# A language-model tower on one core: a rebuilt mixer stage, weights in halves, statistics in the last quarter, and the first quarter's sums copied by ScalarE

### What is the reference?

```python
embs = weight[sequence]                                  # [16, 512, 64]
h = einsum('bsd,btd->bst', embs, embs) / sqrt(64)        # [16, 512, 512]
# mixer
u = layernorm(layernorm(h), gamma, beta)
gates = u @ W_in + b_in                                  # delta, b, c of 128 each
a, tc = sigmoid(delta), tanh(c)
h_t = (1 - a_t) * h_(t-1) + a_t * b_t;  y_t = h_t * tc_t # scan over the 512 tokens
h = h + y @ W_out + b_out + layernorm(h) @ W_skip + b_skip
# MLP, weights 2048 x 512 and 512 x 2048 quantized and dequantized in blocks of 64,
# best of 16 scales by squared error
z = maximum(layernorm(h) @ wq_fc.T, 0)
out = h + (z * z) @ wq_proj.T
```

### Which lines change?

- Mixer: the gather writes into one of two halves of emb3; the copy from emb_next goes, only the repeated first block is still copied. The seven steps of rsqrt on GpSimd become two adds on VectorE and one power on GpSimd. The product with tanh moves from GpSimd to VectorE; the rounding of lhs and y to bf16 moves from VectorE to GpSimd. One semaphore front_ready becomes three. The order of the work on each engine changes.
- Start: the first gate work waits for three of the loads; the arithmetic on the biases comes later, and the order of the rest of the prologue changes.
- Weights: multiply, change, add, transpose and split go by halves, each with its own semaphores; the second half is transposed one group later in the MLP.
- Statistics of the third layernorm leave the mixer. The residual is stored in h_dram, loaded again in the last quarter, and the statistics are taken there; the sums of the four quarters are collected without the scale, and a last step on VectorE scales them and adds the residual.
- First quarter: ScalarE copies the sums out of the banks into res; no residual is loaded or added then.

```diff
-SELECT_AT, SCALE_AT, CLIP_AT, WEIGHTS_AT = 4, 5, 6, 10
+SELECT_AT, SCALE_AT, CLIP_AT, WEIGHTS_AT = 4, 5, 6, (10, 14)
...
         # sync
+            sp.dma_start(gamma_sb[:], gamma).then_inc(wi_in, 16)
+            sp.dma_start(beta_sb[:], beta).then_inc(wi_in, 16)
+            sp.dma_start(wc[:, :, 0:GATES], w_in_v).then_inc(wi_in, 16)
+            sp.dma_start(wc[:, :, GATES:GATES + D], w_skip_v).then_inc(ws_in, 16)
...
+            def after_group(n, g, g_next, e, ph, turn):
...
+                if turn and ph == PHASES - 2:
+                    sp.wait_ge(err_ready, CHUNKS * NS)
+                    load_h(g_next, e)
...
+                if ph == 0 and not turn:
+                    sp.nop().then_inc(acc_in[e], 16)
+                else:
                     load_acc(g_next, e)
+                if ph == PHASES - 1:
+                    load_h(g_next, e)
...
         # gpsimd
-            def take_embeddings(p):
-
-                pool.wait_ge(emb_in, p * 2 * KT * 16 + 2 * KT * 16)
-                pool.tensor_tensor(emb3[:, :, 0:2, :], emb_next[:], one[:].unsqueeze(2).unsqueeze(3).to_broadcast([P, KT, 2, EMB]),
-                                   ALU.mult).then_inc(next_copied, 1)
...
+            def scale_embeddings(p, par):
+
+                pool.wait_ge(var2_ready, p + 1)
+                pool.tensor_tensor(r12[:], var2[:], neg_half[:], ALU.pow).then_inc(r12_ready, 1)
...
             def mixer_step(p, u, h, front, more):
+                for e in range(2):
+                    split_lhs(p, e)
                 if h == 1:
                     pool_scale(pool, u)
-                for e in range(2):
-                    low_lhs(p, e)
-                for e in range(2):
-                    multiply_y(p, e)
-                for e in range(2):
-                    low_y(p, e)
+                if more:
+                    pool.wait_ge(swap_ps, p + 1)
+                    pool.wait_ge(proj_ps, p + 1)
+                    pool.wait_ge(scaled_ready, 2 * p + 2)
+                    gather(p + 2, 0, h)
+                    gather(p + 2, 1, h)
+                if front:
+                    scale_embeddings(p + 1, 1 - h)
+                for e in range(2):
+                    split_y(p, e)
                 if h == 1:
-                    pool_multiply(pool, u)
-                    pool_change(pool, u)
-                if more:
-                    pool.wait_ge(emb3_ready, p + 2)
-                    gather(p + 2, 0)
-                if front:
-                    rsqrt_pair(p + 1)
-                    scale_embeddings(p + 1)
-                if h == 1:
-                    pool_weight(pool, u)
+                    for half in range(2):
+                        pool_multiply(pool, u, half)
+                        pool_change(pool, u, half)
+                        pool_weight(pool, u, half)
                     pool_bias(pool, u)
                 if more:
-                    gather(p + 2, 1)
-                    pool.wait_ge(swap_ps, p + 2)
-                    pool.wait_ge(scaled_ready, 2 * p + 4)
-                    take_embeddings(p + 2)
+                    repeat_first(p + 2, h)
...
         # tensor, mixer_step
-                pe.wait_ge(front_ready, p + 1)
+                pe.wait_ge(swap_sb, p + 1)
                 if front:
-                    mean(p + 1)
+                    mean(p + 1, 1 - h)
+                pe.wait_ge(proj_sb, p + 1)
+                pe.wait_ge(scaled_sb, p + 1)
...
                 residual(p, 0)
+                if front:
+                    pe.wait_ge(alpha_ready, 2 * p + 2)
+                    quadratic(p + 1)
                 pe.wait_ge(y_ready, 2 * p + 2)
-                if front:
-                    quadratic(p + 1)
                 for e in range(2):
                     transpose_rhs(p, e)
                 residual(p, 1)
                 if front:
+                    transpose_scaled(p + 1)
+                    swap(1 - h)
                     pe.wait_ge(bt_lo, 2 * p + 2)
-                    project()
-                    transpose_scaled(p + 1)
+                    project(1 - h)
...
         # scalar
+            def take_group(n, pair, e):
+                act.wait_ge(acc_in[e], pair * 16 + 16)
+                for k in range(KT):
+                    act.wait_ge(o_ps, n * KT + k + 1)
+                    act.activation(res[:, e, k * D:(k + 1) * D], bank[O_BANK + k][:], ACT.Copy).then_inc(o_added, 1)
...
+                    if ph == 0 and j % HC == HC - 1:
+                        at = j // HC
+                        take_group(n + at, i * (BODY // 2) + at // 2, at % 2)
...
         # vector
+            def multiply_y(p, e):
+                dve.wait_ge(scan_done, 2 * p + e + 1)
+                dve.wait_ge(tanh_ready, 2 * p + e + 1)
+                dve.tensor_tensor(gate_y[:, e, :], mix[:, e, 3, :], gate_y[:, e, :], ALU.mult).then_inc(y_ready, 1)
...
                     r = res[:, e, k * D:(k + 1) * D]
-                    dve.scalar_tensor_tensor(out=r, in0=bank[O_BANK + k][:], scalar=res[:, e, KT * D + k:KT * D + k + 1], in1=r,
-                                             op0=ALU.mult, op1=ALU.add).then_inc(o_added, 1)
+                    dve.tensor_tensor(r, bank[O_BANK + k][:], r, ALU.add).then_inc(o_added, 1)
...
+            def finish_group(n, n_all, e):
+                dve.wait_ge(r3_ready, n + 1)
+                for k in range(KT):
+                    r = res[:, e, k * D:(k + 1) * D]
+                    dve.wait_ge(o_added, n_all * KT + KT + k + 1)
+                    dve.scalar_tensor_tensor(out=r, in0=r, scalar=r3_sq[:, e, k:k + 1], in1=h_sb[:, e, k * D:(k + 1) * D],
+                                             op0=ALU.mult, op1=ALU.add).then_inc(out_ready, 1)
...
+                    if j % HC == HC - 1 and ph > 0:
                         add_group(n + s, pair + s // 2, s % 2)
+                    if ph == PHASES - 1:
+                        if j % HC == 1:
+                            statistics(i * BODY + s, i * (BODY // 2) + s // 2, s % 2)
+                        elif j % HC == 2:
+                            aggregate(i * BODY + s, s % 2)
+                        elif j % HC == HC - 1:
+                            finish_group(i * BODY + s, n + s, s % 2)
```

More of the change, by code:

```diff
@@ L179, in build @@
         MLP_W_BANK = (7, 6)
+        wi_in = sem("wi_in")
+        ws_in = sem("ws_in")
         consts_in = sem("consts_in")
@@ L332, in act_shrink, with w_slot, w_bank, act_weights @@
             act_last_square(act, u, s)
[L334 to L339, removed]
+        def w_slot(half, par, part, c):
+            return fc_slot(par, part, c) if half == 0 else pj_slot(par, part, c)
+        def w_bank(half, banks):
+            return tiled(bank[banks[0]][:]) if half == 0 else bank[banks[1]][:]
+        def act_weights(act, u, half, par, c, banks):
+            act.wait_ge(w_t_ps[half], u + 1)
+            act.activation(w_slot(half, par, 0, c), w_bank(half, banks), ACT.Copy).then_inc(w_hi_ready[half], 1)
         def act_loads(act, u, more):
@@ L434, in pool_bias, with pool_weight, pe_weights @@
+        def pool_weight(pool, u, half):
+            pool.wait_ge(deq_step[half], u * 2 + 2)
+            pool.tensor_tensor(half_of(w_q, half), half_of(w_raw, half), half_of(w_clip, half), ALU.add).then_inc(w_q_ready[half], 1)
         def pool_bias(pool, u):
-            pool.wait_ge(w_q_ready, u + 1)
+            pool.wait_ge(w_q_ready[0], u + 1)
             pool.tensor_tensor(w_bias[:], w_q[:, 0:D], bias_c[:], ALU.mult).then_inc(w_bias_ready, 1)
[L439 to L446, removed]
+        def pe_weights(pe, u, half, banks):
+            pe.wait_ge(w_q_ready[half], u + 1)
+            for k in range(KD):
+                at = half * D + k * P
+                last = pe.transpose(bank[banks[half]][:, k * P:(k + 1) * P], w_q[:, at:at + P], ident[:])
+            last.then_inc(w_t_ps[half], 1)
@@ L540, in _, with gather @@
             pool.wait_ge(pool_pro, 2)
-            def gather(p, e):
+            def gather(p, e, par):
                 if e == 0:
@@ L579, in scale_embeddings @@
[L579 to L585, removed]
-            def multiply_y(p, e):
-                pool.wait_ge(scan_done, 2 * p + e + 1)
-                pool.wait_ge(tanh_ready, 2 * p + e + 1)
-                pool.tensor_tensor(gate_y[:, e, :], mix[:, e, 3, :], gate_y[:, e, :], ALU.mult).then_inc(y_ready, 1)
@@ L592, in low_lhs @@
-            def low_lhs(p, e):
+            def scale_embeddings(p, par):
+                pool.wait_ge(var2_ready, p + 1)
+                pool.tensor_tensor(r12[:], var2[:], neg_half[:], ALU.pow).then_inc(r12_ready, 1)
+                pool.wait_ge(r12_ready, p + 1)
+                for which in (1, 0):
+                    pool.tensor_tensor(scaled[:, which], emb3[:, par, :, 0:2, :],
+                                       r12[:, 1 - which].unsqueeze(3).to_broadcast([P, KT, 2, EMB]), ALU.mult).then_inc(scaled_ready, 1)
@@ L678, in _, with gate_offsets @@
```

(140 more changed lines are left out.)

280 lines of the change are left out of this document (128 added, 152 removed).

### What does the profiler show before the change?

How to read it: one execution, slowest core, us unless ns; L and a number is a source line. 1 busy time by engine, 2 the same in 40 slices (tenths; PEclk the granted TensorE clock), 3 DMA queues, 4 the chain that set the end, 5 groups by cost and what they waited for, 6 DMA issues and landing times.

```text
span 1662.2 us, 20168 instructions
## 1 busy us (share of the span) xinstructions
PE 1486.9 (89%) x6397; PEld 710.3 (43%) x6524; DVE 1203.5 (72%) x1451; ACT 1158.9 (70%) x1617; POOL 751.5 (45%) x598
## 2 busy tenths in 40 slices
PE   3667786677599999999999999999999999999998
PEld 3333443334244444444444444444444444444443
DVE  4997897979979888988889898888889722112112
ACT  2766657556769797978788797979788744444443
POOL 4568666673435354352525354353525332222222
PEclk9888988889799999999999999999999999999999
DMA  3023211232124344443445344444444434443442
GB/s 115 1 95 120 95 71 52 92 120 89 63 88 167 147 181 165 183 165 146 184 162 186 140 183 148 173 175 165 171 160 176 158 139 165 171 152 146 167 174 101
DMA packets 59104, 230.56 MB, mean 139 GB/s; under 512 B 6192, under 2 KB 23088, under 8 KB 43184
## 3 DMA queue, kind: packets, MB, share of 16 engines
q1 hardware_dynamic: 40688, 212.12, 34.1%
q10 hardware_dynamic: 16320, 15.73, 3.0%
q0 software_dynamic: 2048, 2.10, 0.6%
HBM read 135.43 MB, written 94.50 MB: 138 GB/s over the span
## 4 chain that ended last, share of the span: by engine, by line
issue 36%; PE 31%; POOL 20%; DVE 9%; ACT 3%; DMA 1%; POOLq 0%; SPq 0%; DVEq 0%; ACTq 0%
POOL g_lo L648 10%; PE bank L859 4%; PE bank L858 4%; PE bank L862 4%; POOL w_q L432 3%; PE bank L848 2%; PE bank L847 2%; PE bank L846 2%; DVE q_dif L368 2%; POOL emb_next L549 2%; POOL w_scaled L417 2%; POOL w_clip L422 1%; PE bank L770 1%; PE bank L786 1%; DVE err L373 1%
## 5 line engine op out<-in xcount | busy, mean ns | idle before, releaser
L648 POOL TENSOR_TENSOR g_lo<-mix,g_hi 128x512 bf16<-128x512 f32 x256 | 344.2, 1345 | 734.4 <-ACT mix L1059 734.4
L368 DVE SCALAR_TENSOR_TENSOR q_dif<-q_left,w_norm 128x1024 f32<-128x1024 uint8 x256 | 383.7, 1503 | 8.9
L859 PE MATMUL bank<-pj_w,g_hi 128*128 128x512 bf16 x1024 | 388.1, 379 | 0.9
L858 PE MATMUL bank<-pj_w,g_hi 128*128 128x512 bf16 x1006 | 381.3, 379 | 0.6
L1053 ACT ACTIVATE mix<-bank,c_bias 128x512 f32<-128x512 f32 x256 | 175.1, 684 | 258.3 <-PE bank L848 253.4
L1284 DVE SCALAR_TENSOR_TENSOR res<-bank,res 128x512 f32<-128x512 f32 x256 | 174.4, 744 | 219.8 <-PE bank L862 219.4
L309 ACT ACTIVATE q_left<-w_norm,q_max 128x1024 uint8<-128x1024 f32 x256 | 290.3, 1142 | 54.6 <-DVE w_norm L360 51.3
L373 DVE TENSOR_REDUCE err<-q_dif 128x16 f32<-128x1024 f32 x256 | 308.2, 1209 | 7.1 <-ACT q_dif L314 7.1
L314 ACT ACTIVATE q_dif<-q_dif,neg_top 128x1024 f32<-128x1024 f32 x256 | 292.0, 1141 | 8.4 <-DVE q_dif L368 8.4
L862 PE MATMUL bank<-pj_w,g_lo 128*128 128x512 bf16 x983 | 287.4, 379 | 1.5
L1058 ACT ACTIVATE g_hi<-mix 128x512 bf16<-128x512 f32 x256 | 160.0, 625 | 3.8
(11 more groups left out here) (160 smaller groups left out, 2024.1 us busy)
## 6 DMA issues: line engine op xcount, KB each, us to landing
acc_dram<-res SPq DMA_DIRECT2D x62, 1026.0 KB, 5.3
res<-acc_dram SPq DMA_DIRECT2D x62, 1026.0 KB, 5.3
x_sb<-x_dram SPq DMA_DIRECT2D x62, 768.0 KB, 6.2
out<-res SPq DMA_DIRECT2D x16, 1024.0 KB, 4.3
x_dram<-x_sb SPq DMA_DIRECT2D x16, 768.0 KB, 4.4
w_next<-w_fc ACTq DMA_DIRECT2D x15, 256.0 KB, 3.7
w_next<-w_proj ACTq DMA_DIRECT2D x15, 256.0 KB, 4.3
w_raw<-w_fc ACTq DMA_DIRECT2D x15, 256.0 KB, 2.8
```

The costliest lines, as they stand in the source:

```text
L368: dve.scalar_tensor_tensor(out=q_dif[:, s % RING, :], in0=q_left[:, s % RING, :], scalar=SHRINKS[s], in1=w_norm[:], op0=ALU.mult, op1=ALU. ...
L648: pool.tensor_tensor(g_lo[:, j % GR, :], act_g[:, j % GR, :], g_hi[:, j % GR, :], ALU.subtract).then_inc(g_lo_ready, 1)
L858: pe.matmul(bank[O_BANK + k][:], ghi, w_h, start=(c == 0), stop=False)
L859: pe.matmul(bank[O_BANK + k][:], ghi, w_l, start=False, stop=False)
```

### What were the times without the change?

| | |
|---|---|
| median of 3 runs | 1663.68 us (1662.66 to 1667.21) |
| the profiled execution | 1664.05 us, its span 1662.2 us |
| TensorE, VectorE, ScalarE, GpSimd busy | 89%, 72%, 70%, 45% of the span |
| add of one sum 128x512 on VectorE (L1284) | 256 times, 744 ns each |
| low part of g on GpSimd (L648) | 256 times, 1345 ns each |
| TensorE busy in 100 to 450 us, per 50 us | 29.49 to 36.71 us |
| TensorE busy in 1500 to 1662 us | 155.73 us |
| granted TensorE clock, mean | 0.962 |

### What happened to the run time?

Change in run time: -1.5%.

The changed kernel takes 1638.37 us (median, 1637.81 to 1639.88) against 1663.58 us before on the same chip: ratio 0.9846, 95% interval 0.9829 to 0.9863, so 25.2 us less where 54 were forecast. The profiled execution took 1639.88 us.

The account below looks back on a forecast made before the run. It took TensorE to bound the MLP and no engine the mixer, where TensorE waits for others. Sum: 1664 - 50 (mixer waits) - 8 (start) - 3 (halves) + 4 (first quarter) + 3 (end) = 1610 us, range 1580 to 1640.

Parts of the forecast that it names:

- 53 were counted: Mixer, 8 steps: forecast 53 us less, 50 from shorter TensorE waits and 3 from overlapping the final quantized halves.
- I count 40 of the 50.9 us, since part will turn into waits for VectorE, and 10 of the 34 us at gate_y: Mixer: removing GpSimd's copy and moving its gate_y product to VectorE cut TensorE's waits, 50 us in all.
- Pairs of about 43 us: Mixer: VectorE's remaining load, below 41 us a pair, leaves room for pairs of about 43 us.
- The rival that the prediction named: Mixer stays on VectorE's and ScalarE's quantization rounds, saturated ScalarE costs 1 us a first-quarter group: about 1672 us; slower 0.05.
- The first quarter, forecast +4 us: First quarter: ScalarE's four copies of 0.61 us a group leave it nearly full, so jitter stalls TensorE: 4 us more.
- The start, -8 us: Start: no 9.99 us wait for the last constant load, bias arithmetic later; 8 us less, gather and weight means remain.
- the end, +3 us: End of the kernel: four sums are added, then scaled in two passes, so it ends 3 us later.
- counted at the end of the mixer, as 3 us: End of the mixer: the final quantized halves overlap, 3 us less.

### Why was the prediction right in its direction and wrong in its size?

**The main cause.** The kernel got faster by 25.2 us and not by the forecast 54 because the rebuilt mixer gave 15.2 us where 53 were counted: every second step of it (the odd pairs, which finish a unit's weights) stayed at 56 us. Such a step is one serial chain through all engines. After the change it starts at ScalarE's last square of a unit, which stands in ScalarE's queue behind the copies of the projections (at 192.65 us in the step of pair 3), runs through VectorE's last sum, selection and norm (193.8 to 203.2 us) to gate_y and TensorE's residual (212.5), and on over GpSimd to the weights (243.6). The change shortened this chain's tail and lengthened its head by as much. Up to the start of the second scan the step of pair 3 took 14.7 us before and 21.6 after, and from there to its end 41.4 before and 34.7 after.

The head grew because the wait that was taken away had covered other work. Before, TensorE stood still for 7.6 us ahead of the gates, for GpSimd's copy of the gathered rows, and in that time ScalarE's last square and VectorE's selection ran: the selection began 4.6 us ahead of the gates. Without the wait the gates come sooner and the selection does not, so that it begins 2.4 us behind them. Shown: with the unit's last rounds moved into an earlier slot, and no work added or left out, the selection began 5.6 us ahead of the gates, the step's two parts were 15.4 and 34.5 us, the odd steps 50 us, the even ones unchanged, the mixer 353.1 instead of 376.9 us and the kernel 1614.01 us. That gives back 24 of the 38 us that the mixer fell short by; the other 14 are not explained by a run.

**The step that failed: "I count 40 of the 50.9 us, since part will turn into waits for VectorE, and 10 of the 34 us at gate_y".** These are TensorE's waits for GpSimd's copy and for GpSimd's product. The first half held: within the mixer TensorE's wait ahead of the mean, all of it for that copy, fell from 50.9 to 6.9 us. But the forecast adds up waits as if they were independent. TensorE only came sooner to the next links: the waits for gate_y grew from 34.0 to 43.0 us instead of falling by 10, those for emb_c from 2.5 to 15.6, those for the weights from 5.6 to 14.2. Together 30.7 us returned, where some 11 were allowed for; TensorE's idle time in the mixer fell by 19.3 us in all.

**"Pairs of about 43 us" because VectorE has room.** The 41 us that the forecast read for VectorE came from one window of 50 us; over the mixer it was busy 43.3 us a pair before the change and 36.5 after it. So room was there, 85 us idle of 377, and of no use: the pairs took 47.1 us on average, 40 and 56 in turn. Even steps did better than forecast; in them TensorE's own work is most of the step (34.6 of 40.0 us in that of pair 2). The rival that the prediction named, that VectorE and ScalarE are held by the quantization's rounds, is half right: for the 24 us that came back it was the place of three rounds in the queues, not their amount.

**GpSimd's tail.** That GpSimd's queue still ends the odd step is true but small: with the weight halves done around the scaling of the embeddings the kernel took 1630.63 us, some 3 us less in an odd step; together with the earlier rounds 1611.92 us, where the earlier rounds alone took 1614.01, a difference within the intervals.

**The first quarter, forecast +4 us, measured +7.3.** The mechanism was right, the size too small: ScalarE came to 185.93 of 200 us busy, and TensorE waited 6.8 us for ScalarE's copies of the sums, where nothing had held it there before. With VectorE as the copier the quarter took 291.2 us and the kernel 1626.67, so ScalarE's copies cost 11.7 us more than VectorE's; the quarter is then 4.4 us shorter than before the change, which hid part of the cost.

**The start, -8 us, measured -9.8; the end, +3 us, measured +2.8.** Both sizes were about right. In the start the loads were what the first matmul waited for, and it began at 10.68 instead of 16.55 us; the other 4 us lie between it and the first gate matmul. At the end the two passes of VectorE follow the last matmul, and from there to the end of the span it took 10.1 us instead of 7.6.

**Not seen: the second and third quarter, -9.2 us.** The split of the weights into halves was only counted at the end of the mixer, as 3 us; the last step there fell by 1.0. Its gain lies in the quarters, where TensorE's transposes had waited 8.7 us for GpSimd's weights and now wait for nothing. That it is the split, and not another part of the change, was not shown by a run of its own.

Open: what holds the odd steps at 50 us after the rounds are moved. TensorE still waits 42 us for gate_y in the mixer then; putting the gates ahead of the first rounds of the new unit was tried only together with a late norm, which brought ScalarE's copies into the chain.

### What carries over to other kernels?

When a wait is taken away in a loop that goes through all engines, follow the chain of one whole round and ask what each engine will wait for when it comes sooner; the sum of idle times ahead of one instruction is no forecast: here 44.0 us of them went and 30.7 came back elsewhere. Ask also what the other engines do during the wait: here it had covered the selection, which then came to stand in the way. Look where the last piece of a background job stands in an in-order queue: here two squares behind copies cost 6 us in each of four steps. And before work goes to an engine, compare its busy share in that stretch with that of the engine it comes from: ScalarE was the fuller one in the first quarter, VectorE had a third to spare.

### What did the hardware show unasked?

VectorE's multiplication of w_norm (128x1024, f32, both inputs in SBUF) took 1.23 us in all 16 cases before, and 2.59 us in the steps of pairs 1, 3 and 5 after the change. In the first of them it starts at 103.66 us, while GpSimd's multiplication of w_scaled runs from 103.27 to 105.17, and GpSimd's next instruction, a copy of 8 elements per partition, then takes 1.19 instead of 0.19 us. The norm came 1.4 us later for it in those steps, on the chain. The Trainium skill, SBUF — State Buffer, section "Who interferes with whom", says that a VectorE instruction with two SBUF inputs contends with a GpSimd instruction that reads SBUF. The 2.59 and 1.19 us agree with it. How much is lost differs: in the step of pair 7 VectorE's multiplication began first, at 392.15 us, and took 1.96 us, and GpSimd's, from 392.99, took 2.88; with the unit's last rounds moved VectorE's took 1.46 us in the step of pair 3, beside a rounding on GpSimd from 185.12 to 186.61. So about 1.1 of the 6 us that this move takes off an odd step are this multiplication's.

The granted TensorE clock was 0.86 over the mixer (54.6 to 431.5 us) and 0.90 (53.1 to 406.2 us) with the rounds moved, where TensorE stood idle 78.7 us and not 94.5. Its busy time there fell from 282.36 to 274.36 us for the same work (a gate matmul from 693 to 644 ns on average, a covariance matmul from 346 to 275). So some 8 of the 23.8 us that the mixer lost, by estimate, went with the higher clock, and the rest with shorter waits.
